# Key logits kept in SBUF, a ring of four query tiles, and six relation copies issued together

### What does this kernel compute?

```python
q = (x @ Wq.T + bq).reshape(b, s, h, hd)
k = (x @ Wk.T + bk).reshape(b, s, h, hd)
v = (x @ Wv.T + bv).reshape(b, s, h, hd)
attn_scores = jnp.einsum('bihd,bjhd->bhij', q, k) / scale
li = x @ rel_W[:, :d].T                      # three logits of each query
lj = x @ rel_W[:, d:].T                      # three logits of each key
logits = li[:, :, None, :] + lj[:, None, :, :] + rel_b
relation_probs = jax.nn.softmax(logits, axis=-1)
bias = jnp.einsum('bijk,hk->bhij', relation_probs, logical_bias)
gate = jax.nn.sigmoid(x @ gate_W.T + gate_b)          # one of each query and head
attn_scores = attn_scores + gate[...] * bias
attn_weights = jax.nn.softmax(attn_scores, axis=-1)
out = jnp.einsum('bhij,bjhd->bihd', attn_weights, v).reshape(b, s, d)
```

### What was edited?

All 8 units' key logits are brought into SBUF once and stay there (`dj` has 8 slots in place of 2), so that no unit of a later chunk brings them again. The query tiles of the row maxima (`qx`) and of the products (`qm`) become one ring of four tiles (`qt`). It is filled by two transfers for each chunk where there were eight; the parts of the keys in `kst` change places so that both uses can read the same tile. SyncE's waits on the scores ahead of the third to sixth copies of a unit go: the six copies of a unit are issued at its first key tile, each as soon as its side is ready. In unit 6 the row bounds go out after the first side's first copies and come back after the second side's first copy. The loop holds 8 chunks in its body where it held 10, and 8 chunks follow it where 2 did.

The functions that only take the slot number on to others are left out of the diff.

```diff
@@ -59,7 +59,8 @@
 M_UNIT = 6
 R_AHEAD, D_AHEAD = 4, 3
 CLAMP_SLOT, ACC_SLOT = 1, 0
-UNROLL, LOOPS = 10, 3
+UNROLL, LOOPS = 8, 3
+QR = 4
 C_MAPS = (13, 14)
 
 
@@ -194,7 +195,7 @@
                                 sp.dma_start(q_dram[:, ab, part, :, pair, :].rearrange("x r t -> r x t"),
                                              parts_of(m)[r:r + 16, part, :].rearrange("r (x t) -> r x t", t=P)).then_inc(stored, 16)
                         else:
-                            for row, part in ((0, 0), (16, 1), (32, 0), (48, 1)):
+                            for row, part in ((0, 0), (16, 0), (32, 1), (48, 1)):
                                 sp.dma_start(kst[64 * ab + row:64 * ab + row + 16, pair, :],
                                              parts_of(m)[r:r + 16, part, :]).then_inc(k_filled[m], 16)
             sp.wait_ge(consts_done, 2)
@@ -454,11 +455,10 @@
         mx = ctx.enter_context(nc.psum_tensor("b_mx", [P, MX_RING, 512], F32))
         acc = ctx.enter_context(nc.psum_tensor("b_acc", [P, 4, P], F32))
 
-        dj = sb("dj", [P, 2, 2, JU])
+        dj = sb("dj", [P, UNITS, 2, JU])
         rst = sb("rst", [P, 2, NB, JU], F16)
         pr = sb("pr", [P, 2, 2, PAIRS * P])
-        qm = sb("qm", [P, 2, PAIRS, P], F16)
-        qx = sb("qx", [P, 2, PAIRS, P], F16)
+        qt = sb("qt", [P, QR, PAIRS, P], F16)
         cm = sb("cm", [P, 2, 2, NB, PAIRS, BI], F16)
         cval = sb("cval", [P, 2, NB, H], F16)
         eye = sb("eye", [P, BI], F16)
@@ -490,22 +490,17 @@
 
             sp.sem_inc(s["sp_waited"], 1)
 
-        def parts_twice(x, ab, part):
-
-            return q_dram[bass.ds(x, 1), ab, part].rearrange("o r q t -> o r (q t)").broadcast_to([2, HD, PAIRS * P])
-
-        def sp_q(sp, x, par, t, arrived):
+        def sp_q(sp, x, par, slot4):
 
             for ab in range(2):
-                for part in range(2):
-                    row = 64 * ab + 32 * part
-                    sp.dma_start(t[row:row + 32, par].rearrange("r q t -> r (q t)"),
-                                 parts_twice(x, ab, part)).then_inc(s[arrived], 16)
+                sp.dma_start(qt[64 * ab:64 * ab + 64, slot4].rearrange("r q t -> r (q t)"),
+                             q_dram[bass.ds(x, 1), ab].rearrange("o a r q t -> o (a r) (q t)").broadcast_to(
+                                 [2, 2 * HD, PAIRS * P])).then_inc(s[f"q_in{par}"], 16)
 
         def sp_dj(sp, u):
 
-            sp.dma_start(dj[:, u % 2].rearrange("p n j -> p (n j)"),
-                         dj_dram[u].rearrange("(k n) j -> k (n j)", k=2).unsqueeze(1).broadcast_to([2, IS, 2 * JU])).then_inc(s[f"dj_in{u % 2}"], 16)
+            sp.dma_start(dj[:, u].rearrange("p n j -> p (n j)"),
+                         dj_dram[u].rearrange("(k n) j -> k (n j)", k=2).unsqueeze(1).broadcast_to([2, IS, 2 * JU])).then_inc(s[f"dj_in{min(u // 2, 1)}"], 16)
 
         def sp_consts(sp, x, par):
 
@@ -555,51 +550,42 @@
 
         @block.sync
         def _(sp):
-            sp_q(sp, 0, 0, qx, "qx_in0")
+            sp_q(sp, 0, 0, 0)
             sp.wait_ge(s["cval_zeroed"], 1)
             for x in range(2):
                 sp_consts(sp, x, x)
             for u in range(2):
                 sp_dj(sp, u)
-            sp_q(sp, 1, 1, qx, "qx_in1")
-            sp_q(sp, 0, 0, qm, "q_in")
+            sp_q(sp, 1, 1, 1)
+            for u in range(2, UNITS):
+                sp_dj(sp, u)
             sp.wait_ge(s["att_zeroed"], 1)
             sp.dma_start(att_dram[0], att[:, :, :].rearrange("p h w -> p (h w)")).then_inc(s["att_out"], 16)
-            for u in range(2, 4):
-                sp.wait_ge(s["d_ready"], 4 * (u - 1))
-                sp_dj(sp, u)
             sp.wait_ge(s["ones_made"], 1)
             for side in range(2):
                 sp_r(sp, 0, 0, side, range(3))
             sp_m_out(sp, 0)
             sp_m_in(sp, 0, 0)
 
-            def chunk(c, par, nth, last):
+            def chunk(c, par, nth, last, slot4):
                 more = not last and not (isinstance(c, int) and c + 2 >= NT)
                 for u in range(UNITS):
                     for step, (side, parts) in enumerate(((0, (0, 1)), (0, (2,)), (1, (0,)), (1, (1, 2)))):
-                        if step != 2:
+                        if step == 0:
                             sp.wait_ge(s["scores_ready"], STEPS * c + max(SPU * u + 2 * min(step, 2), 1))
                             waited(sp)
                         if u + 1 < UNITS:
                             sp_r(sp, c, u + 1, side, parts)
                         elif not last:
                             sp_r(sp, c + 1, 0, side, parts)
-                    if u == M_UNIT and not last:
-                        sp_m_out(sp, c + 1)
-                        sp_m_in(sp, c + 1, 1 - par)
-                    if u + 4 < UNITS or not last:
-                        sp.wait_ge(s["d_ready"], 32 * c + 4 * u + 12)
-                        waited(sp)
-                        sp_dj(sp, (u + 4) % UNITS)
+                        if u == M_UNIT and step == 0 and not last:
+                            sp_m_out(sp, c + 1)
+                        if u == M_UNIT and step == 2 and not last:
+                            sp_m_in(sp, c + 1, 1 - par)
                     if u == 1:
                         sp_att(sp, c)
-                    if u == 2 and not last:
-                        sp_q(sp, c + 1, 1 - par, qm, "q_in")
-                    if u == 3 and more:
-                        sp.wait_ge(s["c_made"], 2 * c + 2)
-                        waited(sp)
-                        sp_q(sp, c + 2, par, qx, f"qx_in{par}")
+                    if u == 2 and more:
+                        sp_q(sp, c + 2, par, (slot4 + 2) % QR)
                     if u + 1 == UNITS and more:
                         sp_consts(sp, c + 2, par)
 
...
@@ -717,11 +703,9 @@
             u, side = g // 2, g % 2
             if g == 0 and n == 0:
                 dve.wait_ge(s[f"const_in{par}"], 80 * nth)
-            if side == 0 and n == 0:
-                dve.wait_ge(s[f"dj_in{u % 2}"], 16 * (UNITS // 2 * x + u // 2 + 1))
             if n == 0 and not (isinstance(x, int) and x == 0 and g < 2):
                 dve.wait_ge(s["e_ready"], 16 * x + g - 1)
-            nc.vector.tensor_scalar(dl[:, side, n], dj[:, u % 2, n], const[:, par, side, n:n + 1], EXP_MAX, ALU.add,
+            nc.vector.tensor_scalar(dl[:, side, n], dj[:, u, n], const[:, par, side, n:n + 1], EXP_MAX, ALU.add,
                                     ALU.min).then_inc(s["d_ready"], 1)
 
         def dve_pair(dve, x, n, bank):
@@ -762,6 +746,7 @@
         def _(dve):
             nc.vector.memset(oT[:, :, :], 1.0).then_inc(s["acc_read"], 1)
             nc.vector.memset(rst[:, :, :, :], 1.0).then_inc(s["ones_made"], 1)
+            dve.wait_ge(s["dj_in0"], 32)
             for n in range(PAIRN):
                 if n % 2 == 0 and n < 2 * R_AHEAD:
                     for k in range(2):
@@ -770,10 +755,11 @@
             for n in range(AHEAD):
                 dve_pair(dve, 1, n, 2 * PAIRN + 2 * n)
+            dve.wait_ge(s["dj_in1"], 16 * (UNITS - 2))
             for n in range(D_AHEAD):
...
@@ -827,28 +811,28 @@
                     for ab in range(2):
                         side, rows = (turn + ab) % 2, slice(64 * ab, 64 * ab + 64)
                         ins = pe.matmul(sc[:, ab, side, pair * IS:pair * IS + IS], kst[rows, pair, jt * P:jt * P + P],
-                                        qm[rows, par, pair, side * IS:side * IS + IS], start=False,
+                                        qt[rows, slot4, pair, side * IS:side * IS + IS], start=False,
                                         stop=(pair == PAIRS - 1), skip_group_check=True)
                         if pair == PAIRS - 1 and turn == 1:
                             ins.then_inc(s["scores_ready"], 1)
 
-        def pe_scores(pe, c, par, jt):
+        def pe_scores(pe, c, par, slot4, jt):
 
             pe_relation(pe, c, par, jt, 0)
             pe_relation(pe, c, par, jt, 1).then_inc(s["relation_done"], 1)
-            pe_products(pe, c, par, jt)
-
-        def pe_pair(pe, x, par, nth, n, bank):
+            pe_products(pe, c, slot4, jt)
+
+        def pe_pair(pe, x, par, nth, slot4, n, bank):
 
             pair, j0 = n // MXU, n % MXU * 512
             if n == 0:
-                pe.wait_ge(s[f"qx_in{par}"], 64 * nth)
+                pe.wait_ge(s[f"q_in{par}"], 32 * nth)
             for ab in range(2):
                 rows = slice(64 * ab, 64 * ab + 64)
-                pe.matmul(mx[:, (bank + ab) % MX_RING, :], qx[rows, par, pair, :], kst[rows, pair, j0:j0 + 512],
+                pe.matmul(mx[:, (bank + ab) % MX_RING, :], qt[rows, slot4, pair, :], kst[rows, pair, j0:j0 + 512],
                           start=True, stop=True).then_inc(s["mx_ready"], 1)
 
-        def pe_step_pair(pe, c, par, nth, jt, slot, last, more):
+        def pe_step_pair(pe, c, par, nth, slot4, jt, slot, last, more):
 
             n = 2 * jt + slot + AHEAD
```

(28 more changed lines are left out.)

### Where does the old version spend its time?

One profiled execution on the slowest core, in us unless ns is written; L12 is line 12 of the kernel. 1 busy time (PEld: TensorE's weight loads), 2 busy tenths in 40 slices (PEclk: granted clock), 3 DMA queues, 4 the chain that ended last, 5 costly groups with the idle time before them and its releaser, 6 DMA issues. The chain is left out here.

```text
span 5013.2 us, 248173 instructions
## 1 busy us (share of the span) xinstructions
PE 3750.1 (75%) x106896; PEld 2787.7 (56%) x106896; DVE 3755.9 (75%) x6310; ACT 3323.6 (66%) x3946; POOL 2024.0 (40%) x1816
## 2 busy tenths in 40 slices
PE   7457777777777777777777778777777776289992
PEld 4225555555555555555555555555555555257772
DVE  4498887888888888888888788888888843167773
ACT  2128777777777777877787777877777883034440
POOL 0114444444444444444444444444444442433335
PEclk8669999999999999999999899999999998589996
DMA  6213333333333333333333333333333335244443
GB/s 107 67 38 95 97 98 95 95 97 98 97 94 93 96 96 97 100 95 94 98 97 95 94 95 95 100 98 98 95 97 98 96 103 190 77 145 146 155 138 113
DMA packets 405084, 510.32 MB, mean 102 GB/s; under 512 B 109296, under 2 KB 343152, under 8 KB 400016
## 3 DMA queue, kind: packets, MB, share of 16 engines
q1 hardware_dynamic: 394800, 476.50, 31.2%
q0 software_dynamic: 6144, 16.79, 1.1%
q10 hardware_dynamic: 3040, 0.98, 0.1%
HBM read 237.99 MB, written 46.40 MB: 57 GB/s over the span
## 5 line engine op out<-in xcount | busy, mean ns | idle before, releaser
L732 DVE TENSOR_REDUCE b_mxp<-b_mx 128x1 f32<-128x512 f32 x4096 | 2579.7, 680 | 531.3 <-PE b_mx L848 509.4
L704 ACT ACTIVATE b_pr<-b_sc 128x1024 f32<-128x1024 f32 x2048 | 1982.4, 1020 | 893.0 <-PE b_sc L829 874.1
L871 PE MATMUL b_acc<-b_pr,vp 128*32 128x128 f32 x32768 | 1207.3, 288 | 25.2 <-issue 23.2
L848 PE MATMUL b_mx<-kst,b_qx 64*128 64x512 f16 x4096 | 849.8, 410 | 415.5 <-DVE b_mxp L732 399.1
L815 PE MATMUL b_sc<-b_cm,b_rst 64*128 64x64 f16 x32768 | 789.9, 196 | 494.8 <-DMA b_rst<-b_rhi 343.0
L627 POOL TENSOR_TENSOR b_ex<-b_ex 128x512 f32<-128x512 f32 x512 | 676.2, 1321 | 990.0 <-ACT b_ex L682 987.3
L815 PEld LDWEIGHTS b_sc<-b_cm,b_rst 64*128 64x128 f16 x32768 | 679.7, 98 | 690.0 <-issue 437.7
L871 PEld LDWEIGHTS b_acc<-b_pr,vp 128*32 128x32 f32 x32768 | 892.9, 115 | 304.9 <-issue 288.8
L724 DVE TENSOR_SCALAR b_dl<-b_dj,b_const 128x512 f32<-128x512 f32 x1024 | 693.5, 679 | 193.7 <-DMA b_dj<-key_logits 191.9
L637 POOL CAST b_rhi<-b_ex 128x512 f16<-128x512 f32 x512 | 325.6, 636 | 1089.4 <-ACT b_ex L691 977.8
L829 PE MATMUL b_sc<-b_qm,kst 64*128 64x64 f16 x32768 | 716.4, 195 | 37.1 <-issue 34.4
(11 more groups left out here) (144 smaller groups left out, 1627.8 us busy)
## 6 DMA issues: line engine op xcount, KB each, us to landing
b_dj<-key_logits SPq DMA_DIRECT2D x256, 512.0 KB
b_rst<-b_rhi SPq DMA_DIRECT2D x1024, 128.0 KB
b_rst<-b_rlo SPq DMA_DIRECT2D x512, 128.0 KB
c_w1r<-in_L_ffn_W_dram SPq DMA_DIRECT2D x23, 1024.0 KB, 4.8
c_w2r<-in_L_ffn_W_dram SPq DMA_DIRECT2D x23, 1024.0 KB, 4.8
expert_tokens<-c_zeros SPq DMA_DIRECT2D x23, 512.0 KB, 6.8
c_xb<-expert_tokens SPq DMA_DIRECT2D x23, 512.0 KB
expert_results<-c_y SPq DMA_DIRECT2D x23, 512.0 KB, 2.9
```

The source lines that it names most:

```text
L704: nc.scalar.activation(pr[:, jt % 2, half, :], sc[:, half].rearrange("p a b -> p (a b)"), ACT.Exp).then_inc(s["p_ready"], 1)
L732: nc.vector.tensor_reduce(mxp[:, head, part:part + 1], mx[:, (bank + ab) % MX_RING, :], AX.X, ALU.max).then_inc(s["mx_used"], 1)
L848: pe.matmul(mx[:, (bank + ab) % MX_RING, :], qx[rows, par, pair, :], kst[rows, pair, j0:j0 + 512], start=True, stop=True).then_inc(s["mx_r ...
L871: ins = pe.matmul(acc[32 * (h % 4):32 * (h % 4) + 32, h // 4, :], vp[:, jt, VW * h:VW * h + 32], pr[:, jt % 2, h % 2].rearrange("p (a h i) ...
```

### How fast was the old version?

| | |
|---|---|
| Time, median of 3 runs | 5028.67 us (5019.67 to 5031.66) |
| Profiled execution | 5015.02 us, its span 5013.2 us |
| Busy share of the span | PE 75%, VectorE 75%, ScalarE 66%, GpSimd 40% |
| Granted TensorE clock, mean | 0.898 |
| DMA queue of SyncE (q1) | 476.50 MB, 31.2% of 16 engines' span |
| `b_dj<-key_logits` | 256 transfers of 512.0 KB |
| `b_rst<-b_rhi` | 1024 transfers of 128.0 KB |
| `b_rst<-b_rlo` | 512 transfers of 128.0 KB |

### Did it help?

Faster: a run takes 9.5% less time than it did.

The changed kernel takes 4543.89 us (4529.84 to 4565.53), beside 5024.17 us of the kernel before on the same chip: a ratio of 0.9049, with a 95% interval of 0.9003 to 0.9095. That is 480 us less, where 319 us were forecast; the time lies under the range.

What follows compares the result with a forecast made beforehand. The prediction took the attention's lockstep engine ring to be bound by TensorE waiting 343 us for relation copies behind the slow reload. It summed 5029 - 343 + 25 for remaining lateness to about 4710 us, range 4600 to 4860 us.

Steps and rivals of the forecast that it cites:

- the copies were stuck behind the slow reload: Attention: relation copies queue behind the key-logit reload; without it they land in a few microseconds, ending TensorE's 343.0 us wait.
- the earlier issue of the copies: SyncE's order in a unit: worth little alone, since the second side's copies are held until its low parts are ready.
- little of VectorE's 192 us of waiting for the logits: Attention: VectorE's 191.9 us wait for key logits yields little, being mostly the same stalls or hidden behind the ring.
- the query transfers are off the path: Query tile loads: the transfers saved by the change are off the path.
- the sum, 5029 - 343 + 25 us: Whole kernel: the old time less nearly all of TensorE's copy wait, plus 25 us for what remains late, about 4710 us.
- The allowance of 25 us: Whole kernel: 25 us added to the forecast time for what remains late.
- the next bound: Attention key tile: 3.76 us falls to 3.43; ScalarE's 2.96 and VectorE's 3.09 us busy, with handing-over losses, lie not far below.
- The loss at the start: Kernel start: a few microseconds lost because 3 MB more are loaded.
- The other side: Relation copies: six issued together delay each other and the row bounds, operand 1 us later per unit, some 5050 us; slower 0.03.

### Why was the prediction wrong?

The main cause of the 480 us: the kernel reloaded 512 KB of key logits for each unit, in a transfer that used about two of the 16 DMA engines, and the relation copies, on which TensorE waits, landed late behind it. When TensorE's waits for the copies went, nearly all of the attention's time at half the granted clock went with them: it was 542.9 us before and 24.0 us after. Cut into two halves by partitions, with the bytes and the order unchanged, the same reload cost 4662.1 us in place of 5026.8 us, and the wait for the copies was gone; with the logits resident and nothing else changed the kernel took 4564.2 us, beside 4543.9 us for the whole change.

- **That the copies were stuck behind the slow reload, and would land in time without it: right.** TensorE's wait for them fell from 343.0 us to 1.2 us. The prediction had read it off one reload that took 12.9 us and one copy that took 9.0 us, and had not said why the reload was slow. While such loads fly almost alone, the trace shows 53 GB/s at a busy share of 0.13, so a reload keeps two engines busy for 9.9 us. That a copy's last part waits on two engines can be counted at one chunk's end in the kernel before: of six copies' 768 packets 672 had started by 2027.6 us, and the last 96, two sixteenths, only behind the reload's last packet, which started at 2030.4 us. The trace doesn't name the engine of a packet; the count says two of 16.
- The Trainium skill, "DMA: Bandwidth & Descriptors", section "Rules for kernel authors", says that "an outermost dim of size c < 16" confines the whole DMA to at most c engines. The reload's source has an outermost dimension of size 2, the two pairs of logits, each then repeated for 64 partitions; by that rule it runs on at most two engines, and the 53 GB/s at 0.13 agree. With a dimension of 64 outermost, as in the run with halves, the copies' wait vanished.
- **That the earlier issue of the copies is worth little by itself: right.** Alone it gave 5021.7 us beside 5026.8 us, a ratio of 0.9997 (0.9986 to 1.0008).
- **That little of VectorE's 192 us of waiting for the logits was to be had for itself: right.** With the narrow reload kept but made five to six units ahead, VectorE's wait fell to 22.6 us, TensorE's wait for the copies rose from 343.0 to 433.0 us, and the time was 5026.0 us. This fits one delay, met by one engine or the other.
- **That the query transfers are off the path: not contradicted for the kernel without the reload.** With the logits resident but the query transfers as before, 20 us of the saving are missing by the medians; the intervals overlap. Beside the reload they had a part in the delay: ahead of the wait of 4.57 us that ended at 1501.27 us in the kernel before, four query transfers had been issued between a reload and the late copies, and while their packets of 2 KB flew, from 1496 to 1498 us, the DMA engines moved 54 GB/s at 0.16.
- **The step that failed is the sum, 5029 - 343 + 25 us: the 343 us of TensorE's wait for the copies taken off, and 25 us added for copies still late.** It priced a wait at its own length, and left TensorE's busy time as it was. In the attention the stage became 489.7 us shorter, and by TensorE's time 341.8 us of that are the wait, as forecast, but another 151.1 us are busy time, for the same matmuls. The granted clock fell in such waits: in one of 4.57 us it went to 0.50, and the next four groups took 1.36 us longer than one tile later. In the kernel before, a matmul's mean busy time was 44.8 ns in the stretches at 0.50 and 27.6 ns outside them. Over the stage the clock rose from 0.93 to 1.00. The prediction had that 0.93 in its row and did not use it. VectorE was awaited 51.5 us less as well, and the rest of TensorE's idle time took 54.7 us back. The allowance of 25 us was also too much: 1.2 us of lateness remained.
- **That the next bound lies not far below: right.** A tile went from 3.76 to 3.31 us, and VectorE is now busy 95% of the stretch, where it was 82%. The loss at the start was small, as forecast: the first exponential of the scores came at 343.1 us, and at 336.9 us before.
- **The other side, six copies at once that delay each other by 1 us in each of 256 units, did not come about:** issuing the copies together alone left the time the same (ratio 0.9997), and in the changed kernel TensorE waits 1.2 us for them. Its price, "some 5050 us", doesn't follow from its own terms either: 256 us on top of 4711 us are 4967 us.

Open is why the reload in halves leaves 118 us that the resident logits save. TensorE's idle time without a visible releaser is 291 us there and 144 us in the changed kernel. Some of it may be a cost of the traffic itself, but this wasn't tried.

### What carries over to other kernels?

A mean DMA share of 0.32 can hide a transfer that fills two engines: look for stretches in which the rate is flat and low (here 53 GB/s at 0.13) and ask which transfer is in flight. Its shape may be all that has to change; here the cut into two halves alone gave 365 of the 480 us. And when a wait of TensorE goes, count in the busy time that the clock gives back after it, if the granted clock of the stage is under 1.00: here 151 us beside a wait of 342 us.

### What had not been expected of the hardware

In a single wait of 4.57 us the granted clock halved, and it fell before TensorE worked again: cut finer, it was 1.00 from 1500.50 to 1500.75 us, 0.86 in the next quarter and 0.50 from 1501.00 us, and TensorE's first matmul came at 1501.27. The work behind the wait then paid for it: the clock was 0.50 from 1502 to 1504 us and back at 1.00 from 1504.50 on. And taking VectorE's wait for the logits down from 191.9 to 22.6 us moved the time by no measurable amount (a ratio of 0.9994, 0.9984 to 1.0004), as TensorE's wait for the copies grew by 90.0 us in its stead.
